# A fused cross-attention kernel: query projections evicted by two engines in turns, two contexts loaded transposed element by element, instruction lists in a new order

### What is the reference?

```python
# layer 0, per batch b
memory_proj = einsum('bme,de->bmd', memory, W_mem)
scores = einsum('bnd,bmd->bnm', hidden_states, memory_proj) / sqrt(D)
memory_context = einsum('bnm,bmd->bnd', softmax(scores), memory_proj)
gate = sigmoid(concat([hidden_states, memory_context]) @ W_gate + b_gate)
x = rmsnorm(hidden_states + gate * memory_context, norm_w)
# layer 1
q = layernorm(x, ln_q_g, ln_q_b) @ Wq * scale          # 16 heads of 64
k, v = split(media @ Wkv, 2)
sim = where(media_mask, q @ k.T, neg_inf)
x = x + tanh(attn_gate) * ((softmax(sim) @ v) @ Wo)
x = x + tanh(ff_gate) * (gelu(layernorm(x, ln_ff_g, ln_ff_b) @ W1) @ W2)
```

### What was edited?

ScalarE gets every query bank with an odd number in the order and VectorE the others. The tiles 0 to 2 of contexts 2 and 3 are no longer transposed on the core: two DMAs, issued by ScalarE in stage "gatemem", read them from HBM with the axes swapped (384 columns of 128 partitions each, single values of 4 bytes) straight into `ctxT`. The stages ("ctxT", 2) and ("ctxT", 3) are gone from all lists. `ctx_sb` is still loaded as before. All four lists have a new order.

```diff
+        keys_in = {b: sem(f"keys_in{b}") for b in (2, 3)}
...
-                    "q": [(dve["q"], c)], "h2T": [(dve["h2T"], c)],
+                    "q": [((act, dve)[1 - c % 2]["q"], (c + 1) // 2)], "h2T": [(dve["h2T"], c)],
...
                     elif kind == "gatemem":
                         sc.wait_ge(pe["gatem"], 1)
                         nc.scalar.copy(gate_mem_pair[:, HI, 0:D], path.bank(st)[:, 0:D]).then_inc(act["gatew"], 1)
+                        with nc.allow_non_contiguous_dma(reason="the context comes transposed"):
+                            for b in (2, 3):
+                                sc.dma_start(ctxT[:, b, 0:HOT * P], ctx_in[b, 0:HOT * P, :].rearrange("m e -> e m")
+                                             ).then_inc(keys_in[b], 16)
...
+                    elif kind == "q" and c % 2:
+                        b, j = st[1:]
+                        sc.wait_ge(pe["q"], c)
+                        if b:
+
+                            sc.wait_ge(pe["scores"],
+                                       path.score_no("head", b - 1, path.last_unit(2 * j + 1), T - 1) + 1)
+                        nc.scalar.copy(q_sb[:, 2 * j:2 * j + 2, :],
+                                       path.bank(st)[:, :].rearrange("p (i n) -> p i n", i=2)
+                                       ).then_inc(act["q"], 1)
...
-                    elif kind == "q":
+                    elif kind == "q" and c % 2 == 0:
...
                                     te.wait_ge(act["y"], path.at[("y", b)])
-                                    te.wait_ge(dve["ctxT"], max(path.at[("ctxT", b)], path.hot_keys_in() if b else 0))
+                                    if b > 1:
+                                        te.wait_ge(keys_in[b], 16)
+                                        te.wait_ge(dve["ctxT"], path.hot_keys_in())
```

An example of the new order, the start of TENSOR_ORDER:

```diff
-    ("branch", "PE"), ("v", "hot", 0, 0), ("v", "hot", 0, 1), ("ctxT", 1), ("k", "hot", 0), ("ctxT", 2), ("weights",),
-    ("spread", "ctx", 0, 0), ("xT", 1), ("gatemem",), ("u", 0), ("k", "hot", 2), ("gate", 0), ("y", 1),
...
+    ("branch", "PE"), ("v", "hot", 0, 0), ("v", "hot", 0, 1), ("k", "hot", 0), ("weights",), ("xT", 1),
+    ("spread", "ctx", 0, 0), ("ctxT", 1), ("gatemem",), ("u", 0), ("k", "hot", 2), ("k", "hot", 1), ("k", "hot", 3),
```

More of the change, by code:

```diff
@@ L45 @@
     ("xT", 0), ("ctxT", 0), ("y", 0), ("tiles",), ("ctxT", "hot"), ("scores", "ctx", 0, 0), ("look", "PE"),
-    ("branch", "PE"), ("v", "hot", 0, 0), ("v", "hot", 0, 1), ("ctxT", 1), ("k", "hot", 0), ("ctxT", 2), ("weights",),
-    ("spread", "ctx", 0, 0), ("xT", 1), ("gatemem",), ("u", 0), ("k", "hot", 2), ("gate", 0), ("y", 1),
-    ("k", "hot", 1), ("scores", "ctx", 1, 0), ("v", "hot", 2, 0), ("k", "hot", 3), ("k", "hot", 5), ("k", "hot", 4),
-    ("xhT", 0), ("k", "hot", 6), ("k", "hot", 7), ("xT", 2), ("spread", "ctx", 1, 0), ("q", 0, 0), ("v", "hot", 1, 1),
+    ("branch", "PE"), ("v", "hot", 0, 0), ("v", "hot", 0, 1), ("k", "hot", 0), ("weights",), ("xT", 1),
@@ L50 @@
+    ("spread", "ctx", 0, 0), ("ctxT", 1), ("gatemem",), ("u", 0), ("k", "hot", 2), ("k", "hot", 1), ("k", "hot", 3),
+    ("gate", 0), ("y", 1), ("k", "hot", 5), ("v", "hot", 2, 0), ("scores", "ctx", 1, 0), ("k", "hot", 4),
+    ("k", "hot", 6), ("xhT", 0), ("k", "hot", 7), ("xT", 2), ("spread", "ctx", 1, 0), ("q", 0, 0), ("v", "hot", 1, 1),
     ("scores", "head", 0, 0), ("q", 0, 1), ("u", 1), ("scores", "head", 0, 1), ("q", 0, 2), ("spread", "head", 0, 0),
-    ("gate", 1), ("avlo", 0, 0), ("scores", "head", 0, 2), ("av", 0, 0), ("v", "hot", 1, 0), ("q", 0, 3),
@@ L52 @@
[L52 to L66, removed]
@@ L67 @@
-    ("ff1", 0, 1), ("avlo", 3, 0), ("scores", "head", 3, 2), ("av", 3, 0), ("ff1", 0, 2), ("ff1", 0, 0),
-    ("avlo", 3, 1), ("scores", "head", 3, 3), ("av", 3, 1), ("wo", 3, 0), ("ff1", 0, 3), ("spread", "head", 3, 2),
[2 rows of a table removed]
+    ("gate", 1), ("avlo", 0, 0), ("scores", "head", 0, 2), ("av", 0, 0), ("q", 0, 3), ("v", "hot", 1, 0),
+    ("spread", "head", 0, 1), ("wo", 0, 0), ("xhT", 1), ("y", 2), ("avlo", 0, 1), ("scores", "head", 0, 3),
+    ("av", 0, 1), ("q", 1, 0), ("scores", "ctx", 2, 0), ("spread", "head", 0, 2), ("q", 1, 2), ("avlo", 0, 2),
@@ new lines @@
+    ("scores", "head", 1, 0), ("av", 0, 2), ("v", "hot", 2, 1), ("wo", 0, 1), ("spread", "head", 0, 3), ("q", 1, 1),
+    ("spread", "ctx", 2, 0), ("xT", 3), ("spread", "head", 1, 0), ("u", 2), ("avlo", 0, 3), ("scores", "head", 1, 1),
+    ("av", 0, 3), ("gate", 2), ("avlo", 1, 0), ("scores", "head", 1, 2), ("av", 1, 0), ("wo", 0, 2), ("q", 1, 3),
+    ("wo", 0, 3), ("y", 3), ("spread", "head", 1, 1), ("xhT", 2), ("avlo", 1, 1), ("scores", "head", 1, 3),
+    ("av", 1, 1), ("wo", 1, 0), ("q", 2, 0), ("spread", "head", 1, 2), ("scores", "ctx", 3, 0),
@@ new lines @@
+    ("spread", "head", 1, 3), ("q", 2, 2), ("avlo", 1, 2), ("scores", "head", 2, 0), ("av", 1, 2), ("wo", 1, 1),
+    ("q", 2, 1), ("spread", "ctx", 3, 0), ("wo", 1, 2), ("spread", "head", 2, 0), ("v", "hot", 3, 0), ("avlo", 1, 3),
+    ("scores", "head", 2, 1), ("av", 1, 3), ("u", 3), ("avlo", 2, 0), ("scores", "head", 2, 2), ("av", 2, 0),
+    ("wo", 1, 3), ("v", "hot", 3, 1), ("gate", 3), ("q", 2, 3), ("spread", "head", 2, 1), ("wo", 2, 0),
+    ("spread", "head", 2, 2), ("xhT", 3), ("avlo", 2, 1), ("scores", "head", 2, 3), ("av", 2, 1), ("q", 3, 0),
@@ new lines @@
+    ("q", 3, 1), ("avlo", 2, 2), ("scores", "head", 3, 0), ("av", 2, 2), ("wo", 2, 1), ("h2T", 0, 0),
+    ("spread", "head", 2, 3), ("wo", 2, 2), ("avlo", 2, 3), ("scores", "head", 3, 1), ("av", 2, 3), ("q", 3, 2),
+    ("q", 3, 3), ("h2T", 0, 1), ("spread", "head", 3, 0), ("wo", 2, 3), ("spread", "head", 3, 1), ("ff1", 0, 1),
+    ("avlo", 3, 0), ("scores", "head", 3, 2), ("av", 3, 0), ("ff1", 0, 2), ("ff1", 0, 0), ("avlo", 3, 1),
[5 rows of a table added]
+)
+SCALAR_ORDER = (
+    ("wmem",), ("xT", 0), ("xpair",), ("y", 0), ("branch", "ACT"), ("hotpair",), ("splitk",), ("splitv",),
+    ("v", "hot", 0, 0), ("exp", "ctx", 0, 0), ("k", "hot", 0), ("weights",), ("xT", 1), ("spread", "ctx", 0, 0),
+    ("splitq", 0), ("gatemem",), ("v", "hot", 0, 1), ("u", 0), ("k", "hot", 2), ("k", "hot", 1), ("splitq", 1),
+    ("gate", 0), ("k", "hot", 3), ("y", 1), ("fuse", 0), ("mask",), ("k", "hot", 5), ("exp", "ctx", 1, 0),
+    ("k", "hot", 4), ("k", "hot", 6), ("v", "hot", 2, 0), ("xhT", 0), ("xT", 2), ("spread", "ctx", 1, 0),
+    ("splito", 0), ("q", 0, 0), ("splito", 1), ("exp", "head", 0, 0), ("v", "hot", 1, 1), ("q", 0, 1), ("u", 1),
+    ("exp", "head", 0, 1), ("spread", "head", 0, 0), ("q", 0, 2), ("gate", 1), ("fuse", 1), ("av", 0, 0),
+    ("spread", "head", 0, 1), ("q", 0, 3), ("exp", "head", 0, 2), ("xhT", 1), ("v", "hot", 1, 0), ("y", 2),
+    ("av", 0, 1), ("exp", "head", 0, 3), ("q", 1, 0), ("spread", "head", 0, 2), ("exp", "ctx", 2, 0), ("av", 0, 2),
+    ("rms", 0), ("exp", "head", 1, 0), ("spread", "head", 0, 3), ("v", "hot", 2, 1), ("q", 1, 2), ("q", 1, 1),
+    ("q", 1, 3), ("spread", "ctx", 2, 0), ("spread", "head", 1, 0), ("u", 2), ("xT", 3), ("av", 0, 3), ("gate", 2),
+    ("fuse", 2), ("exp", "head", 1, 1), ("av", 1, 0), ("exp", "head", 1, 2), ("spread", "head", 1, 1), ("xhT", 2),
+    ("y", 3), ("av", 1, 1), ("k", "hot", 7), ("exp", "head", 1, 3), ("spread", "head", 1, 2), ("exp", "ctx", 3, 0),
+    ("spread", "head", 1, 3), ("q", 2, 0), ("q", 2, 2), ("av", 1, 2), ("exp", "head", 2, 0), ("spread", "ctx", 3, 0),
+    ("spread", "head", 2, 0), ("q", 2, 1), ("av", 1, 3), ("v", "hot", 3, 0), ("exp", "head", 2, 1), ("av", 2, 0),
+    ("u", 3), ("q", 2, 3), ("exp", "head", 2, 2), ("gate", 3), ("fuse", 3), ("spread", "head", 2, 1),
+    ("spread", "head", 2, 2), ("xhT", 3), ("split1", 0), ("av", 2, 1), ("q", 3, 0), ("exp", "head", 2, 3),
+    ("av", 2, 2), ("split1", 1), ("q", 3, 1), ("h2T", 0, 0), ("spread", "head", 2, 3), ("exp", "head", 3, 0),
+    ("v", "hot", 3, 1), ("av", 2, 3), ("exp", "head", 3, 1), ("h2T", 0, 1), ("q", 3, 2), ("q", 3, 3),
+    ("spread", "head", 3, 0), ("spread", "head", 3, 1), ("av", 3, 0), ("exp", "head", 3, 2), ("rms", 1),
[5 rows of a table added]
+)
@@ new lines @@
+VECTOR_ORDER = (
+    ("wmem",), ("any",), ("xT", 0), ("ctxT", 0), ("xpair",), ("flag",), ("branch", "DVE"), ("ctxT", "hot"),
+    ("v", "hot", 0, 0), ("k", "hot", 0), ("scores", "ctx", 0, 0), ("hotpair",), ("q", 0, 0), ("splitk",),
+    ("wo", 0, 0), ("v", "hot", 0, 1), ("norm", "ctx", 0, 0), ("weights",), ("spread", "ctx", 0, 0), ("ctxT", 1),
+    ("lnq",), ("xT", 1), ("gatemem",), ("v", "hot", 2, 0), ("u", 0), ("k", "hot", 2), ("k", "hot", 1), ("splitq", 0),
+    ("splitq", 1), ("k", "hot", 3), ("gate", 0), ("rms", 0), ("scores", "ctx", 1, 0), ("xhat", 0), ("k", "hot", 5),
+    ("norm", "ctx", 1, 0), ("k", "hot", 4), ("xhT", 0), ("xT", 2), ("spread", "ctx", 1, 0), ("k", "hot", 6),
+    ("k", "hot", 7), ("v", "hot", 1, 1), ("scores", "head", 0, 0), ("q", 0, 1), ("q", 0, 2), ("norm", "head", 0, 0),
```

(69 more changed lines are left out.)

### What did one profiled run look like?

One profiled execution on the slowest core, in us unless ns is written; L12 is line 12 of the kernel. 1 busy time (PEld: TensorE's weight loads), 2 busy tenths in 40 slices (PEclk: granted clock), 3 DMA queues, 4 the chain that ended last, 5 costly groups with the idle time before them and its releaser, 6 DMA issues.

```text
span 218.0 us, 5222 instructions
## 1 busy us (share of the span) xinstructions
PE 202.5 (93%) x1868; PEld 169.1 (78%) x1868; DVE 152.2 (70%) x529; ACT 134.3 (62%) x416; POOL 73.3 (34%) x74
## 2 busy tenths in 40 slices
PE   7879999997999999799999879999996999999993
PEld 3448877895879889688968858888784889988993
DVE  2599996779887779877569989997683674524410
ACT  4476659783896438684768646776999650248400
POOL 2042061494074302266403716783463001400000
PEclk9999999999999999999999999999997999999999
DMA  6993230006000000000000000050000000200011
GB/s 208 340 328 136 68 129 2 3 0 195 0 2 3 0 5 5 0 2 3 0 5 3 0 0 5 3 162 30 5 2 0 3 0 0 78 24 0 3 51 56
DMA packets 9300, 10.11 MB, mean 46 GB/s; under 512 B 1330, under 2 KB 8116, under 8 KB 9268
## 3 DMA queue, kind: packets, MB, share of 16 engines
q1 hardware_dynamic: 8468, 9.32, 13.1%
q10 hardware_dynamic: 800, 0.39, 0.6%
HBM read 8.66 MB, written 1.05 MB: 45 GB/s over the span
## 4 chain that ended last, share of the span: by engine, by line
PE 60%; DVE 15%; ACT 12%; issue 5%; POOL 4%; DMA 2%; ACTq 1%; POOLq 0%; DVEq 0%
PE bank L529 37%; PE spread_banks L1358 7%; ACT expd L780 6%; PE bank L1325 4%; PE spread_banks L1477 3%; DVE expd L1014 3%; PE bank L1309 2%; PE bank L1368 2%; DMA ctx_sb<-in_ctx_dram 2%; POOL probs L646 1%; ACT L877 1%; DVE stats L910 1%; DVE x_sb L1053 1%; DVE fused L1043 1%; DVE fused L1041 1%
## 5 line engine op out<-in xcount | busy, mean ns | idle before, releaser
L646 POOL TENSOR_TENSOR probs<-expd,row_rcp 128x512 f32<-128x512 f32 x39 | 41.6, 1081 | 55.0 <-DVE row_rcp L1024 53.8
L780 ACT ACTIVATE expd<-expd,neg_max 128x128 f32<-128x128 f32 x128 | 49.6, 390 | 3.7 <-DVE neg_max L1014 3.7
L1014 DVE CUSTOM_DVE_ANT_0 expd<-bank,mask_bias 128x128 f32<-128x128 f32 x128 | 28.2, 285 | 7.3 <-PE bank L1325 7.2
L529 PE MATMUL bank<-wo_pair,oT_pair 128*128 128x256 f32 x192 | 26.5, 288 | 0.0
L529 PE MATMUL bank<-xhT_pair,wq_pair 128*128 128x256 f32 x192 | 25.8, 287 | 0.3 <-DVE xhT_pair L1084 0.3
L529 PEld LDWEIGHTS bank<-wo_pair,oT_pair 128*128 128x128 f32 x192 | 23.8, 190 | 2.3 <-issue 2.3
L529 PEld LDWEIGHTS bank<-xhT_pair,wq_pair 128*128 128x128 f32 x192 | 23.9, 191 | 2.1 <-issue 1.1
L1358 PE MATMUL spread_banks<-ident,probs 128*128 128x128 f32 x160 | 22.0, 275 | 3.5 <-DVE oT_pair L1124 1.6
L780 ACT ACTIVATION_READ_ACCUMULATOR expd<-expd,neg_max 128x1 f32 x128 | 24.1, 188 | 0.0
L529 PE MATMUL bank<-wq_pair,gelu_pair 128*128 128x256 f32 x192 | 23.7, 283 | 0.0
L529 PEld LDWEIGHTS bank<-wq_pair,gelu_pair 128*128 128x128 f32 x192 | 23.4, 192 | 0.1
(11 more groups left out here) (164 smaller groups left out, 359.9 us busy)
## 6 DMA issues: line engine op xcount, KB each, us to landing
stage<-in_L_xattn_W_dram SPq DMA_DIRECT2D x2, 1024.0 KB, 5.9
x_sb<-in_x_dram SPq DMA_DIRECT2D x4, 256.0 KB, 7.4
wkv_sb<-in_L_xattn_Wkv_dram SPq DMA_DIRECT2D x2, 512.0 KB, 5.2
stage<-in_L_xattn_Wq_dram SPq DMA_DIRECT2D x1, 1024.0 KB, 8.2
stage<-in_L_xattn_Wo_dram SPq DMA_DIRECT2D x1, 1024.0 KB, 5.9
out_dram<-x_sb SPq DMA_DIRECT2D x8, 128.0 KB, 2.3
ctx_sb<-in_ctx_dram SPq DMA_DIRECT2D x4, 192.0 KB, 6.1
probs<-in_L_xattn_W_gate_dram SPq DMA_DIRECT2D x1, 512.0 KB, 7.3
```

The lines of the kernel that those rows point to most:

```text
L529: last = nc.tensor.matmul(bank_ap, lhs(a), rhs(c), start=start and n == 0, stop=stop and n == 2)
L646: nc.gpsimd.tensor_tensor(probs[:, r, :].rearrange("p (h k) -> p h k", h=hb), expd[:, r, :].rearrange("p (h k) -> p h k", h=hb), row_rcp[: ...
L780: last = nc.scalar.activation(here, here, ACT.Exp, bias=neg_max[:, r, h:h + 1], scale=-1.0, accum_out=row_sum[:, r, h:h + 1])
L1014: last = nc.vector.tensor_tensor_reduce(expd[:, r, h * w:(h + 1) * w], SC[n % 2][:, h * w:(h + 1) * w], mask_bias[:, first:first + w], -1. ...
```

### How long did it take before?

| | before |
|---|---|
| time, median of 3 (us) | 219.4 (218.91 to 219.63) |
| profiled execution: its own time (us) | 219.83 |
| its span (us) | 218.0 |
| PE busy | 202.5 (93%) |
| DVE busy | 152.2 (70%) |
| ACT busy | 134.3 (62%) |
| POOL busy | 73.3 (34%) |
| chain that ended last: PE, DVE, ACT | 60%, 15%, 12% |
| DMA packets, bytes | 9300, 10.11 MB |

### What was expected?

TensorE was taken to bound the kernel, busy 202.5 of 218.0 us. From 219.4 us, 0.7 for transposes gone and 1.3 for shorter waits were subtracted, giving 217.4 us, range 214.0 to 221.0 us.

### Faster or slower?

The edit cost 13.3% of the run time.

| | before | after |
|---|---|---|
| time, median of 4 (us) | 219.16 | 248.37 (247.45 to 249.6) |
| ratio, 95% interval | | 1.1335 (1.1276 to 1.1394) |
| profiled execution: its own time (us) | 219.83 | 247.45 |
| its span (us) | 218.0 | 245.6 |

What follows compares the result with a forecast made beforehand.

Steps and rivals of the forecast that it cites:

- what it costs ScalarE to issue the two loads: ScalarE gains eight query copies of about 0.58 us and two DMA issues, some 5.5 us, not on the path by itself.
- What one value costs: In the element-wise loads: 10 to 16 ns per small packet, 6,144 values per DMA engine, so 31 to 49 us per context.
- The loads would be just in time: Issued near 19 us, context 2 lands at 50 to 68 us, context 3 at 81 to 117; scores began at 60.8 and 96.6.
- The way to a slower kernel that the prediction named: At 20 ns a value TensorE waits some 20 us for context 2, 25 more for context 3; ends near 264 us.
- The gain elsewhere: On TensorE: some 0.7 us from six transposes gone, and 1.3 us from shorter waits.
- The expected way: Shorter TensorE waits for VectorE's and ScalarE's copies out of the spread banks; 1 to 2 of 5.2 us back.
- the six transposes: TensorE's transposes for contexts 2 and 3, three taking 0.49 us; their removal saves some 0.7 us for both contexts.

### Why the prediction missed

The prediction was 217.4 us, faster; measured were 248.37 us.

**The step that failed: what it costs ScalarE to issue the two loads.** The prediction put them down as "two DMA issues" of ordinary length and gave ScalarE some 5.5 us more in all, none of it on the path. Measured were 0.375 us for the first and 29.0 us for the second. ScalarE runs its list in order, and right behind the issue it had the two small copies that TensorE's first gate waits for. TensorE stood still for 27.9 us and then ran its next 3.15 us of work in 5.67 us, as the granted clock had fallen to half (1.2 GHz). These 30.4 us are the loss of 29.2 us and some 1 us that came back elsewhere. It was shown from several sides: the two loads alone, put into the kernel before, took it from 219.76 to 249.9 us (one run); the changed kernel with the same loads issued by SyncE took 217.87 us; and with both still issued by ScalarE, but the second once the first had landed, 217.9 us.

**What one value costs came out inside the estimate, in part by luck.** The estimate was 10 to 16 ns per value and DMA engine, 31 to 49 us per context. With 3,072 values per engine in 32.0 us the first load took 10.4 ns a value, issue to landing. But the estimate was worked out from the summed time of single packets, and that isn't the pace of a stream of them. ScalarE's queue in the kernel after between 30 and 40 us, when the first load's values were under way (packets, MB, share of 16 engines' time):

```profile
q10 hardware_dynamic: 17002, 0.07, 189.0%
```

The packets' times add up to 189% of the 16 engines' time, 17.8 ns a packet, while each engine passed a value every 9.4 ns: they overlap. By the measure of the estimate the cost would have been 17.8 ns, above its range. The same working on two other slices of the kernel before, 15.0 to 15.2 and 15.2 to 15.4 us, would have given 24 and 31 ns.

The Trainium skill, page "VectorE: DVE Perf Modes", section "The three transpose paths", says that a DMA copy that transposes by strides is 19 times slower than the crossbar transpose when the innermost stride of the destination is large. With the 1,309 ns that it has for 128x128 bf16 that would be an estimate of 25 us for 16,384 values and 75 us for a context. Here the values are float32 and lie side by side in the destination, so the condition isn't met, and the measured 32.0 us decides.

**The loads would be just in time: true, but decided nothing.** They landed at 49.6 and 84.1 us, ahead of the 60.8 and 96.6 us at which the kernel before reads them. With SyncE as the issuer, context 2 landed at 58.7 us and was read at 59.06. What a late one costs was seen with one load issued by ScalarE and the other by SyncE: context 2 landed at 76.2 us, TensorE waited 17.1 us for it, and the kernel took 236.67 us (one run).

**The way to a slower kernel that the prediction named had the right part and the wrong mechanism.** It had TensorE waiting for late contexts at 20 ns a value and ended near 264 us. In the changed kernel TensorE has no wait for a context in its list; it waited for copies of the engine that issued the loads.

**The gain elsewhere was near the forecast, and what makes it is open in part.** Expected were 2.0 us. With the loads issued by SyncE the ratio to the kernel before is 0.9916 (0.9863 to 0.9969), some 1.8 us; with the second load issued later by ScalarE it is 0.9949 (0.9917 to 0.998), some 1.1 us. The expected way shows in TensorE's waits: for VectorE's part of the attention output from 1.6 to 0.4 us, and for ScalarE's copy of the probabilities from 1.5 us to no row, while another of 2.1 us stayed and the one for ScalarE's `expd` grew from 0.4 to 1.3 us. With the loads alone in the old lists the 1.6 and 1.5 us stayed, so the new lists or the query turns shortened them. Which of the two, and what the six transposes are worth, is open; the changed kernel without the loads had the two stages put back at hand-picked places, with waits of 1.8 and 1.1 us of their own, and took 222.97 us.

### What carries over to other kernels?

A DMA issue isn't free because the last one in the trace took 0.4 us: count the pieces of the load ahead of it in the same queue, and have no engine with near work issue behind a load of tens of thousands of pieces. Give such loads to an engine whose list has room, or issue the next when the last has landed (217.87 and 217.9 us here, against 248.37); and don't run two of them side by side if one is due early. Where an engine stands still and its wait ends in "issue", look at the rows of its DMA queue: a trace of the kernel before can't show a hold that only the new load makes.

### What did the runs show of the hardware?

- An issue was held for the load of single values ahead of it in its own queue, whatever its own shape: a plain load of 1 MB behind 49,152 single values held SyncE for 29.4 us, against 0.37 us without them. Seven such holds were measured, and each was let go 1.2 to 2.9 us before the load ahead landed. In the kernel before, where no load of so many single values is ahead, SyncE issued 22 loads in 14 us and none took more than 1.37 us. What in the chip holds it was not tried.
- Two queues had separate holds and one common rate: 17,002 values in 10 us with ScalarE's queue alone, 8,581 and 8,579 with both. The Trainium skill, page "DMA: Bandwidth & Descriptors", section "Queues, rings and completion order", has the two queues as rings on "the same 16 SDMA engines"; by that rule they share the rate, and the trace agrees.
- A load of 1 MB on the other queue took longer beside the single values, but not by their time: Wo took 8.7 us to land in the changed kernel and 5.9 us before.
